# Key rows of a delta rule turned in memory once, and loaded three chunks at a time

**Profile.** One profiled execution on the slowest core, in us unless ns is written; L12 is line 12 of the kernel. 1 busy time (PEld: TensorE's weight loads), 2 busy tenths in 40 slices (PEclk: granted clock), 3 DMA queues, 4 the chain that ended last, 5 costly groups with the idle time before them and its releaser, 6 DMA issues. The chain is left out here.

```text
span 1893.1 us, 54568 instructions
## 1 busy us (share of the span) xinstructions
PE 1397.2 (74%) x16680; PEld 952.1 (50%) x16680; DVE 1005.8 (53%) x4272; ACT 922.6 (49%) x2423; POOL 420.6 (22%) x575
## 2 busy tenths in 40 slices
PE   8655499999996347745647999998877740899990
PEld 4343134443443245523336777776555530899990
DVE  1378323333334266559957999885556660233333
ACT  1143399999995213452323444443222220777760
POOL 0032200000001000035611111111054544355550
PEclk9876599999998568877755555555656555899995
DMA  3012533333330700113342332331011113876747
GB/s 77 4 49 98 103 50 50 49 49 49 49 49 21 288 7 25 32 54 152 167 167 69 88 88 76 80 88 29 2 29 26 31 27 125 246 206 208 209 128 200
DMA packets 152213, 167.79 MB, mean 89 GB/s; under 512 B 47855, under 2 KB 128957, under 8 KB 150206
## 3 DMA queue, kind: packets, MB, share of 16 engines
q1 hardware_dynamic: 132390, 133.98, 26.5%
q0 software_dynamic: 13504, 26.54, 4.4%
q10 hardware_dynamic: 6232, 6.14, 1.3%
HBM read 101.67 MB, written 66.53 MB: 89 GB/s over the span
## 5 line engine op out<-in xcount | busy, mean ns | idle before, releaser
L652 ACT ACTIVATE att_e<-tower_banks,att_guard 125x750 f32<-125x750 f32 x384 | 336.8, 882 | 31.9 <-PE tower_banks L567 29.0
L567 PE MATMUL tower_banks<-att_piece_b,att_piece_a 96*125 96x375 bf16 x768 | 208.1, 355 | 19.6 <-issue 8.0
L567 PEld LDWEIGHTS tower_banks<-att_piece_b,att_piece_a 96*125 96x125 bf16 x768 | 76.0, 137 | 177.5 <-ACT att_e L652 167.8
L581 PE MATMUL tower_banks<-att_e,att_values 125*32 125x375 f32 x1536 | 163.0, 496 | 0.0
L2127 POOL DMA_INDIRECT result_rows<-experts_y,experts_index x128 | 127.9, 999 | 133.5 <-DVE experts_y L2250 111.2
L1664 POOL DMA_INDIRECT slot_rows<-finish_rows,finish_slot_in x96 | 114.8, 1195 | 168.6 <-issue 97.2
L1210 POOL TENSOR_TENSOR coef_products<-delta_values_k_all 128x675 f32 (+8 forms) x72 | 77.4, 1090 | 258.4 <-PEq L1218 196.2
L1442 PE MATMUL tower_banks<-delta_kv,delta_state 32*32 32x10 f32 x4800 | 112.3, 204 | 24.9 <-ACT delta_state L1488 10.8
L2205 ACT ACTIVATE experts_inner<-tower_banks,routing_b 128x240 f32<-128x240 f32 x256 | 105.8, 461 | 46.4 <-PE tower_banks L2160 46.3
L1224 PE MATMUL tower_banks<-coef_products,tower_block_sum 128*128 128x504 f32 (+5 forms) x192 | 81.4, 577 | 63.6 <-ACTq L1262 45.7
L2160 PE MATMUL tower_banks<-experts_xT,experts_w_chunks 128*128 128x240 f32 x512 | 117.8, 374 | 13.3 <-issue 12.6
(11 more groups left out here) (259 smaller groups left out, 2606.3 us busy)
## 6 DMA issues: line engine op xcount, KB each, us to landing
routing_w<-moe_w SPq DMA_DIRECT2D x128, 256.0 KB
chunk_coefficients<-coef_out SPq DMA_DIRECT2D x8, 2812.5 KB, 8.3
delta_coef<-chunk_coefficients SPq DMA_DIRECT2D x25, 900.0 KB, 5.1
delta_k_rows<-key_rows SPq DMA_DIRECT2D x600, 5.0 KB
head_pieces<-heads_pieces SPq DMA_DIRECT2D x8, 1125.0 KB, 5.3
att_piece_a<-head_pieces SPq DMA_DIRECT2D x96, 93.8 KB
att_piece_b<-head_pieces SPq DMA_DIRECT2D x96, 93.8 KB
slot_rows<-expert_of_batch_zeros POOLq DMA_DIRECT2D x6, 1290.0 KB, 12.2
```

The lines of the kernel that those rows point to most:

```text
L567: mm = nc.tensor.matmul(psum[2 * (q % 2) + half][0:TT, 0:HALF], piece_a[:, g, q, j * TT:(j + 1) * TT], piece_b[:, g, q, half * HALF:(half ...
L581: mm = nc.tensor.matmul(psum[4 + half][32 * q:32 * q + 32, 0:HALF], values[0:TT, s % EBUFS, q, :, :].rearrange("p a f -> p (a f)"), e[0:TT ...
L652: nc.scalar.activation(e[0:TT, s % EBUFS, q, :].rearrange("p (a t) -> p a t", a=2), psum_banks[0:TT, 2 * (q % 2):2 * (q % 2) + 2, 0:HALF], ...
```

**Starting point.**

| what | value |
|---|---|
| time, median of 3 runs | 1885.52 us (1882.38 to 1891.4) |
| profiled execution, its own time | 1894.9 us |
| its span | 1893.1 us |
| key-row update matmuls, first and last start | 977.3 and 1298.2 us |
| VectorE busy from 1200 to 1300 us, in the loop | 89.03 us of 100 |
| TensorE (matmul) busy from 1200 to 1300 us | 91.09 us of 100, granted clock 0.50 |
| one coefficient store (2812.5 KB), issue to landing | 8.3 us (median of 8) |
| one load of coefficients in the loop (900 KB), issue to landing | 5.1 us (median of 25) |

**Task.**

```python
def step(S, inp):
    qt, kt, vt, bt = inp
    pred = jnp.einsum('bhk,bhkv->bhv', kt, S)
    S = S + jnp.einsum('bhk,bhv->bhkv', kt, bt * (vt - pred))
    o = jnp.einsum('bhk,bhkv->bhv', qt, S)
    return (S, o)
```

**Patch.** The coefficient stage first issues 32 transfers from HBM to HBM, on SP's queue, that copy the key rows into a second tensor ordered by (group of heads, odd or even batch, step in chunk, chunk, batch, 32 values). Each moves 750 pieces of 128 bytes. The stage ends only when they have landed. The delta loop then issues 8 transfers for three chunks together, in place of 24; each has 10 pieces, one per partition, of 3x4x32x4 = 1536 bytes, and there are two buffers of three chunks. A buffer is filled when the chunk three before the first of its three is done.

```diff
--- before.py
+++ after.py
@@ -1152,7 +1152,7 @@
                 batches(dve, body)
 
 
-def triangular_coefficients(nc, k_all, beta, coef_dram, psum, block_sum):
+def triangular_coefficients(nc, k_all, beta, k_rows_dram, k_turned_dram, coef_dram, psum, block_sum):
 
 
 
@@ -1162,7 +1162,7 @@
         inv = m.sbuf("inv", [128, NCH, 2, SUB, SUB])
         out = m.sbuf("out", [128, 2, NCH, NCOEF])
         term = m.sbuf("term", [128, 2 * NCH, SUB - 1])
-        names = "products_ready products_free dots_psum dots_free dve_chain beta_ready neg_ready cross_ready zeroed cross_done out_ready out_free stored gate"
+        names = "products_ready products_free dots_psum dots_free dve_chain beta_ready neg_ready cross_ready zeroed cross_done out_ready out_free stored turned gate"
         s = {n: m.sem(n) for n in names.split()}
 
         groups = []
@@ -1191,6 +1191,11 @@
             @block.sync
             def _(sp):
                 sp.sem_inc(s["out_free"], 2)
+                for b in range(B):
+                    for w in range(4):
+                        sp.dma_start(k_turned_dram[w, b % 2, :, :, b // 2, :],
+                                     k_rows_dram[b, :, 32 * w:32 * w + 32].rearrange("(c t) k -> t c k", t=C)
+                                     ).then_inc(s["turned"], 16)
 
                 def body(b, u):
                     sp.wait_ge(s["out_ready"], b + 1)
@@ -1200,6 +1205,7 @@
                     sp.wait_ge(s["stored"], 16 * b + 16)
                     sp.sem_inc(s["out_free"], 1)
                 pairs(sp, body)
+                sp.wait_ge(s["turned"], 16 * 4 * B)
 
             @block.gpsimd
             def _(pool):
@@ -1322,14 +1328,14 @@
 TURNS = (NCH - RING) // (2 * RING)
 
 
-def delta_rule(nc, io, k_all, v_all, snaps, k_rows_dram, coef_dram, psum, ident):
+def delta_rule(nc, io, k_all, v_all, snaps, k_turned_dram, coef_dram, psum, ident):
 
     u_all = v_all
 
     with Memory(nc, "delta") as m:
         masks = m.sbuf("masks", [128, 2])
         kv = m.sbuf("kv", [128, RING, B, 2 * C])
-        k_rows = m.sbuf("k_rows", [128, RING, B // 2, 32])
+        k_rows = m.sbuf("k_rows", [128, 2, RING, B // 2, 32])
         coef = m.sbuf("coef", [128, 2, B, RING, NCOEF])
         state = m.sbuf("state", [128, B, 32])
 
@@ -1340,7 +1346,7 @@
         u_rows = m.sbuf("u_rows", [128, RING, STREAMS, BS // 2, 64])
         loaded, gate, pool_gate, zeroed = m.sem("loaded"), m.sem("gate"), m.sem("pool_gate"), m.sem("zeroed")
         kv_ready = m.sem("kv_ready")
-        rows_ready = [m.sem(f"rows_ready{u}") for u in range(RING)]
+        rows_ready = [m.sem(f"rows_ready{k}") for k in range(2)]
         coef_ready = [m.sem(f"coef_ready{k}") for k in range(2)]
         coef_free = m.sem("coef_free")
         r_psum = [m.sem(f"r_psum{x}") for x in range(STREAMS)]
@@ -1386,13 +1392,16 @@
                         sp.dma_start(coef[:, half].rearrange("p b c k -> p b (c k)"),
                                      coef_dram[:, :, bass.ds(c, RING), :].rearrange("b p c k -> p b (c k)")
                                      ).then_inc(coef_ready[half], 16)
+                    if u > 0:
+                        return
                     if not isinstance(c, int):
                         sp.wait_ge(s_psum[1], 2 * (c - RING) + 2)
                     for w in range(4):
                         for odd in range(2):
                             at = 32 * w + 16 * odd
-                            src = k_rows_dram[odd:B:2, bass.ds(c * C, C), 32 * w:32 * w + 32].rearrange("b t k -> t b k")
-                            sp.dma_start(k_rows[at:at + C, u, :, :], src).then_inc(rows_ready[u], 16)
+                            sp.dma_start(k_rows[at:at + C, half].rearrange("t u p k -> t (u p k)"),
+                                         k_turned_dram[w, odd, :, bass.ds(c, RING), :, :].rearrange("t u p k -> t (u p k)")
+                                         ).then_inc(rows_ready[half], 16)
                 chunks(sp, body)
 
             @block.gpsimd
@@ -1443,26 +1452,26 @@
                                                   kv[rows, u, b, 0:C], start=False, stop=True, skip_group_check=True)
                     mm.then_inc(r_psum[x], 1)
 
-                def add_updates(c, u, x, turn):
-                    if x == 0:
-                        pe.wait_ge(rows_ready[u], 128 * turn + 128)
+                def add_updates(c, u, x, half, uses):
+                    if x == 0 and u == 0:
+                        pe.wait_ge(rows_ready[half], 128 * uses)
                     for part in range(BS // 2):
                         pass_gate(pe, u_ready[x], 2 * c + part + 1, gate)
                         for w in range(4):
                             rows = slice(32 * w, 32 * w + 16 + C)
                             mm = nc.tensor.matmul(state_bank(x, part)[32 * w:32 * w + 32, :],
-                                                  k_rows[rows, u, x * BS // 2 + part, :], u_rows[rows, u, x, part, 0:64],
+                                                  k_rows[rows, half, u, x * BS // 2 + part, :], u_rows[rows, u, x, part, 0:64],
                                                   start=False, stop=False, skip_group_check=True)
                         mm.then_inc(s_psum[x], 1)
 
                 def body(c, u, first, turn, half, uses, bank, tile):
                     residuals(c, u, 0, bank)
                     if not first:
-                        add_updates(c - 1, (u - 1) % RING, 1, None)
+                        add_updates(c - 1, (u - 1) % RING, 1, half if u > 0 else 1 - half, None)
                     residuals(c, u, 1, bank)
-                    add_updates(c, u, 0, turn)
+                    add_updates(c, u, 0, half, uses)
                 chunks(pe, body)
-                add_updates(NCH - 1, RING - 1, 1, None)
+                add_updates(NCH - 1, RING - 1, 1, 0, None)
 
             @block.scalar
             def _(act):
@@ -2304,6 +2313,7 @@
 
     pieces_dram = nc.dram_tensor("head_pieces", (B, 2 * PIECES, D, L), BF16).ap()
     k_rows_dram = nc.dram_tensor("key_rows", (B, L, D), FP32).ap()
+    k_turned_dram = nc.dram_tensor("turned_key_rows", (4, 2, C, NCH, B // 2, 32), FP32).ap()
     coef_dram = nc.dram_tensor("chunk_coefficients", (B, 128, NCH, NCOEF), FP32).ap()
     slots_dram = nc.dram_tensor("slot_rows", (NEXP * SLOTS, ROW), FP32).ap()
     pairs_dram = nc.dram_tensor("result_rows", (B * L * ACTIVE, D), FP32).ap()
@@ -2343,9 +2353,9 @@
             with Memory(nc, "delta_rates") as r:
                 beta = r.sbuf("beta", [128, B, L])
                 delta_projections(nc, io, h, mean, rstd, k_all, q_all, v_all, beta, k_rows_dram, psum, ident)
-                triangular_coefficients(nc, k_all, beta, coef_dram, psum, block_sum)
+                triangular_coefficients(nc, k_all, beta, k_rows_dram, k_turned_dram, coef_dram, psum, block_sum)
             snaps = a.sbuf("snaps", [128, TURNS, B, 32])
-            delta_rule(nc, io, k_all, v_all, snaps, k_rows_dram, coef_dram, psum, ident)
+            delta_rule(nc, io, k_all, v_all, snaps, k_turned_dram, coef_dram, psum, ident)
             finish(nc, io, h, stats, mean, rstd, k_all, q_all, v_all, snaps, None, slots_dram, banks, psum, ident, ones)
 
         with Memory(nc, "routing") as a:
```

**Outcome.** Change in run time: -0.37%.

| | before | after |
|---|---|---|
| time, median of 20 runs each, same chip | 1884.64 us | 1877.4 us |
| ratio, 95% interval | | 0.9963 (0.9952 to 0.9975) |
| span of the profiled execution | 1893.1 us | 1875.3 us |
| delta loop, first to last start of the first VectorE product of a stream | 320.5 us (975.47 to 1295.94) | 312.9 us (969.09 to 1281.96) |
| coefficient stage, first zeroing of a buffer to last store issued | 144.0 us (816.2 to 960.2) | 144.3 us (808.9 to 953.2) |

The kernel is 7.2 us faster, and in the profiles (one execution of each kernel) the delta loop is 7.6 us shorter. The two spans differ by 17.8 us, but 7.3 us of that lie ahead of the coefficient stage, where the code is the same; such a part of one profiled execution is not the change's.

A forecast was written before the change was run, and what follows sets the result against it. Issuing transfers on SP's queue was taken to pace the delta loop, and after the change the chain through TensorE, VectorE and ScalarE. 1885.5 - 16 (loop) + 4 (copy's stall) = 1873.5 us; predicted 1873 us, range 1865 to 1915 us.

The forecast's parts named there:

- 4 us for the copy: Coefficient stage: the copy takes 43 us, has about 39 us before it stalls the stage, so adds 4 us.
- the loop's term: Delta loop: 8 transfers for 24 save 13.5 us of pace and about 3 us of first-turn stall, 16 us in all.
- the pace of one late stretch taken for all 75 chunks: Delta loop: 4.25 us per chunk falls to the chain's 4.07 us; 75 x 0.18 = 13.5 us fall away.
- The first turns: Start of the delta loop: about 3 us less of the stall in which the first turn waits for its rows.
- Longer pieces and fewer packets by themselves gain nothing.: Delta loop's row transfers: piece length and packet count alone give no gain, since DMA is far from full there.
- the feared case: Copy in the coefficient stage takes 70 to 86 us, third batch waits 31 to 47 us, time 1900 to 1917 us.

**Why the prediction was right in direction, and its gain too large.**

The forecast was 1873 us, a gain of 12.5 us made of 16 us from the delta loop less 4 us for the copy. Measured were 1877.4 us against 1884.64 us, a gain of 7.2 us (ratio 0.9963, 0.9952 to 0.9975). The direction held, and so did the mechanism, though only in the later part of the loop; two terms were mis-sized. The change of 0.37% fell in the band to which the forecast gave the least chance (within 0.5%, 0.16), and inside its wide range of 1865 to 1915 us. That 1873 us came within 4.4 us is in part luck: the loop's term was over 8 us too large, and the copy's, with the other sign, 4 us.

**The main cause.** In the delta loop SyncE's queue had more issue work than time: 24 key-row transfers and one coefficient load for three chunks took it 12.61 us (mean of 19 rounds), while the chain through TensorE, VectorE and ScalarE needs 12.2 us. The queue fell behind until each coefficient load came too late, and VectorE waited 13 times, 9.7 us in sum, in the last 14 of the 25 groups of three chunks. From 1030 to 1290 us the queue itself never waited for another engine; with the change it waited 186 us of the loop. With 8 transfers VectorE's waits for coefficients are gone, and the last 14 groups take 171.15 us in place of 176.32 us. This was tested from both sides. With 8 transfers but the old pieces of 128 bytes (20,278 packets more than with the change) the same 14 groups took 171.10 us and the kernel 1877.55 us. With the old 24 transfers, no copy, and only the coefficient load moved from SyncE to ScalarE, they took 170.18 us. So it is the issue work on one queue, not the packets, that set the pace of these groups. How much of the 7.2 us this explains is less sure: a kernel with the old loop and the copy added, read by nothing, took 174.99 us there, so the gain of these groups is 5.2 us against the one trace and 3.8 us against the other. The Trainium skill (DMA: Bandwidth & Descriptors, section "Issuing engines are not separate DMA queues") says that starting transfers from several engines saves only the sequencer's time to start them, which is "usually small relative to the DMA itself". The trace agrees with the first half: issued by ScalarE, the coefficient load took 5.1 us to land, as it did when issued by SyncE. What counted here is that the time to start them was not small beside the loop's round: 24 transfers of 5 KB held the queue for 11.3 us of every 12.6.

**The step that failed: the pace of one late stretch taken for all 75 chunks.** The forecast read 12.75 us per three chunks at 1206 us, took 12.2 us as the chain's, and multiplied the difference of 0.18 us per chunk by 75, 13.5 us. Measured: 5.2 us. Two things were wrong. The queue's rounds go 12.4 and 12.76 us in turn, mean 12.61, and a long one was read; the mean would have given (12.61 - 12.21) x 25 = 10 us. And a queue that is a little too slow delays nothing until its head start is used up. Groups 4 to 10 took 85.23 us before and 85.47 us after: in them the kernel already ran at the chain's pace, though the queue's rounds were as long as later. Before the change the load for the 5th group was issued 7.8 us ahead of the product that needs it, the load for the 11th 5.1 us ahead, which is just its time to landing. Only from the 11th group on did the lateness reach VectorE, so the excess of some 0.37 us was paid 14 times, not 25. Two kernels with slightly shorter rounds bear this out: at 12.54 us (the copy added, nothing else) the waits began at the 13th period, at 12.46 us (long pieces, still 24 transfers) at the 15th.

**The first turns.** The forecast gave 3 us to a stall in which the first turn waits for its rows; the first three groups are 2.7 us shorter. The size was right, but a wait for rows is not shown to be the reason: no line of TensorE's waits there, before or after, names the row transfers. Those groups still take 46.29 us where three at the chain's pace take 36.7, and most of what is left are stops of TensorE that wait for nothing the profile shows. TensorE's waits from 970 to 1015 us with the change:

```profile
PE tower_banks L1451 <- issue: 6.2, 5, 1.6
...
PE tower_banks L1462 <- issue: 2.5, 2, 1.3
```

Before, 975 to 1025 us, the two read:

```profile
PE tower_banks L1442 <- issue: 9.2, 4, 4.0
...
PE tower_banks L1453 <- issue: 2.4, 3, 1.6
```

So the stops fell by 11.6 - 8.7 = 2.9 us, about the 2.7 us that these groups gained. They go with the number of row transfers: the four kernels with 24 took 47.56 to 49.00 us for the first three groups, the two with 8 took 45.71 and 46.29 us. What these stops are wasn't tested and stays open.

**"Longer pieces and fewer packets by themselves gain nothing."** No run contradicts this. With turned rows but still 24 transfers the last 14 groups took 173.24 us, 3.1 us less than before, but only 1.8 us less than with the old short pieces and the same copy (174.99 us), and the whole kernel was not faster than that one (1881.14 against 1880.51 us). Two kernels with the same loop code differ there by 1.3 us, so a gain of long pieces is not shown. With 8 transfers the piece length makes no difference (171.10 us with short pieces, 171.15 us with long ones).

**The copy.** The forecast took 28.5 ns per packet, the mean of the loop, and so 43 us for the copy, with a stall of 4 us; the feared case was 70 to 86 us. Measured: issued from 806.9 us on, about 0.9 us apart, the last at 835.2 us, before the first coefficient store at 839.1 us; 13.5 ns per packet, and the batches of the stage keep their 16.3 us. Its packets had ended by about 838 us, so it took some 31 us; at 13.5 ns alone 24,000 packets on 16 busy engines would take 20 us, but the transfers started 0.9 us apart and the engines were 62% busy. Added to the kernel before by itself the copy cost no time (1880.51 against 1884.41 us; why that kernel was 3.9 us faster is not known). The term was 4 us too large; it made the forecast less wrong. The mean packet was a poor price for it. Most of the loop's bytes are in packets of 900 bytes, seven times as long as the copy's, which is a likely reason and was not tested by itself.

**What to carry to other kernels.**

Count what a queue has to issue in one round of a loop, beside the round of the compute chain; here 3% more was enough for the queue to set the pace in the end, but only after its head start is gone, so cost the loop by its late part and its early part apart. When the queue is full, the cheapest cure may be to issue one transfer from an engine that waits at that moment, as ScalarE does here: that alone took the late waits away and made the loop as short as with the change (312.65 against 312.9 us), without rearranging any data. By its time as a whole, 1879.99 us, that kernel can't be told from the one with only the copy added.

**What the runs showed of the hardware that was not expected.**

- The time SyncE needs to issue a row transfer hardly depends on its pieces in this loop: 8 transfers took 3.56 to 3.69 us, in the rows read, with 10 pieces of 1536 bytes each and with 120 pieces of 128 bytes each. The copy's transfers of 750 pieces started about 0.9 us apart.
- Copies from HBM to HBM in pieces of 128 bytes ran at 13.5 ns per packet and engine, with the 16 engines 62% busy; they ended within the 33 us ahead of the first store.
